# Graph network on eight cores: key tiles first, the heads' end reordered, the feed-forward's high and low parts dealt out anew

## What was changed

In the projection the key tiles come before the first query tile, the key weights are loaded between the second and third part of x, VectorE splits them before it takes the statistics of the second half of the tokens, and eight spare transposes stand where TensorE multiplied the bias columns. At the heads' end the last group is weighed like all others, in one call with four heads interleaved, and the sixth tile's output is projected ahead of it. In the feed-forward GpSimd no longer subtracts: VectorE makes all low parts, of w1 in two halves; the high part of every odd inner tile is rounded by ScalarE; and the following layers' weights are split between the additions of the output tiles, no longer between the second chunk's inner tiles.

```diff
     XQ = 4
-    SEQ = [("X", 0), ("X", 1), ("K", 0, 0), ("Q", 0, 0), ("X", 2), ("X", 3), ("K", 0, 1), ("K", 1, 0), ("K", 1, 1), ("Q", 1, 0),
+    SEQ = [("X", 0), ("X", 1), ("K", 0, 0), ("X", 2), ("X", 3), ("K", 0, 1), ("K", 1, 0), ("K", 1, 1), ("Q", 0, 0), ("Q", 1, 0),
...
                 sp.dma_start(x_tok[:, part, :], x_t[:, part, :]).then_inc(x_loaded[j], 16)
-            for i, w in ((1, wk), (0, wq), (2, wv)):
+                if j == XQ // 2 - 1:
+                    sp.dma_start(w_raw[1][:], wk.rearrange("(c p) n -> p c n", p=P)).then_inc(w_in[1], 16)
+            for i, w in ((0, wq), (2, wv)):
...
                             shift_columns(1)
-                            order_columns(1)
+                            keep_busy(8)
...
                 if tile == ("K", 0, 0):
+                    order_columns(1)
+                if tile == ("X", 3):
...
                     shift_columns(0)
-                if tile == ("Q", 0, 0):
+                if tile == ("K", 1, 0):
...
             dve.tensor_copy(col[:], ps_c[:, 0:4 * DC].rearrange("p (i c) -> p i c", i=4)).then_inc(col_made, 1)
-            statistics(1)
             dve.wait_ge(col_made, 1)
-            dve.tensor_scalar(q_gain[:], col[:, 0, :], SCALE, None, ALU.mult).then_inc(gain_made, 1)
-            for c in range(DC):
-                dve.tensor_copy(shift_wide[:, c, :], col[:, 1, c:c + 1].to_broadcast([P, P])).then_inc(wide_made, 1)
-            dve.wait_ge(gain_made, 1)
...
             low_weights(1)
+            statistics(1)
+            dve.tensor_scalar(q_gain[:], col[:, 0, :], SCALE, None, ALU.mult).then_inc(gain_made, 1)
...
                     sum_columns(1)
+                    dve.wait_ge(gain_made, 1)
...
                     bias_columns(1)
+                if tile == ("K", 0, 1):
                     low_weights(0)
-                if tile == ("Q", 0, 0):
                     sum_columns(0)
+                if tile == ("K", 1, 0):
+                    high_weights(2)
+                if tile == ("K", 1, 1):
+                    low_weights(2)
                     bias_columns(0)
-                if tile == ("X", 2):
-                    high_weights(2)
-                if tile == ("K", 0, 1):
-                    low_weights(2)
+                    for c in range(DC):
+                        dve.tensor_copy(shift_wide[:, c, :], col[:, 1, c:c + 1].to_broadcast([P, P])).then_inc(wide_made, 1)
...
+        TURN_ATT = [H - 1] * (T - 1) + [H - 2]
...
             slots += [("turn", n, 0), ("turn", n, 1)]
-            slots += [("raw", g - 1)] * (g > 0 and h == 5) + [("out", g - 2)] * (g > 1 and h == 1) + [("att", g - 1)] * (g > 0 and h == 7)
+            slots += [("raw", g - 1)] * (g > 0 and h == 5) + [("out", g - 2)] * (g > 1 and h == 1) + [("att", g - 1)] * (g > 0 and h == TURN_ATT[g])
...
                     att_high(g - 2)
+                if n == LAST:
+                    att_high(T - 2)
...
                     first_norm.normalise(act, h - H // 2)
-            att_high(T - 2)
...
                 if hg == NG - 1:
-                    mm.then_inc(group_out, 1)
-            def weigh_last(n):
-                pe.wait_ge(evac_a, n + 1)
-                pe.wait_ge(evac_d, n + 1)
-                r = n % GROUP
-                for c in range(T):
-                    mm = pe.matmul(ps_o[HD * r:HD * r + HD, (T - 1) % 2, NG - 1, :], v[:, c, H - GROUP + r, :],
-                                   probT[n // GROUP % 2][:, r, c, :], start=(c == 0), stop=(c == T - 1))
-                if n == LAST:
...
                     project(g - 2)
-                if GROUP <= n < LAST and n % GROUP == GROUP - 1:
+                if n >= GROUP and n % GROUP == GROUP - 1 and n < LAST or n == LAST - 1:
                     weigh(n // GROUP - 1)
-                if n == LAST - 2:
-                    weigh(n // GROUP - 1)
-                if n >= LAST - 2:
-                    weigh_last(n - 1)
-                if g > 0 and h == 7:
+                if g > 0 and h == TURN_ATT[g]:
                     turn_att(g - 1)
-            weigh_last(LAST)
             project(T - 2)
+            weigh(STEPS // GROUP - 1)
...
                     att_low(g - 2)
+                if n == LAST:
+                    att_low(T - 2)
...
                     first_norm.aggregate(dve)
-            att_low(T - 2)
...
-        names = ("w_part w1_high w_split w2_high w2_split z_full zT_made zT_high zT_low h_full h_gelu h_high h_low_d h_low_p "
+        w1_half = [slice(k * FW // 2, (k + 1) * FW // 2) for k in range(2)]
+        names = ("w_part w1_high w1_split w2_high w2_split z_full zT_made zT_high zT_low h_full h_gelu h_high_a h_high_d h_low "
                  "stat_part stats_done rstd_part rstd_done z_done res_done out_full x_done")
-        (w_part, w1_high, w_split, w2_high, w2_split, z_full, zT_made, zT_high, zT_low, h_full, h_gelu, h_high, h_low_d, h_low_p,
+        (w_part, w1_high, w1_split, w2_high, w2_split, z_full, zT_made, zT_high, zT_low, h_full, h_gelu, h_high_a, h_high_d, h_low,
...
-            pool.wait_ge(w1_high, 1)
-            pool.tensor_tensor(w1_lo[:], w1_raw, w1_hi[:].bitcast(F32), ALU.subtract).then_inc(w_split, 1)
+            pool.wait_ge(h_low, 1)
             residual(0)
-            for c in range(NC):
-                for f in range(1, FT, 2):
-                    pool.wait_ge(h_high, FT * c + f + 1)
-                    pool.tensor_tensor(h_lo[:, f, :], h[f % 2][:], h_hi[:, f, :].bitcast(F32), ALU.subtract).then_inc(h_low_p, 1)
-                    if f == 3 and c + 1 < NC:
-                        norm_consts(c + 1)
-                if c + 1 < NC:
-                    residual(c + 1)
+            for c in range(1, NC):
+                norm_consts(c)
+                residual(c)
...
             act.wait_ge(preload.loaded, preload.count)
-            act.activation(w1_hi[:], w1_raw, ACT.Identity).then_inc(w1_high, 1)
+            act.activation(w1_hi[:, :, w1_half[0]], w1_raw[:, :, w1_half[0]], ACT.Identity).then_inc(w1_high, 1)
             split_high(0)
+            act.activation(w1_hi[:, :, w1_half[1]], w1_raw[:, :, w1_half[1]], ACT.Identity).then_inc(w1_high, 1)
...
                     if n >= 2:
-                        act.wait_ge(h_low_p if f % 2 else h_low_d, n // 2)
+                        act.wait_ge(h_low, n - 1)
                     act.activation(h[f % 2][:], ps_h[f % 2][:], ACT.Gelu, bias=b1_col[:, f:f + 1]).then_inc(h_gelu, 1)
+                    if f % 2:
+                        act.wait_ge(h_gelu, n + 1)
+                        act.activation(h_hi[:, f, :], h[f % 2][:], ACT.Identity).then_inc(h_high_a, 1)
...
-            pe.wait_ge(w_split, 1)
...
                     n = FT * c + f
+                    if c == 0 and f * P % (FW // 2) == 0:
+                        pe.wait_ge(w1_split, f * P // (FW // 2) + 1)
...
-                            pe.wait_ge(h_low_p if f % 2 else h_low_d, FT // 2 * c + f // 2 + 1)
+                            pe.wait_ge(h_low, FT * c + f + 1)
...
-            def next_weights(f):
-                if f < following.pieces:
-                    following.vector(dve, f, ps_f)
-                if f == FT - 4:
-                    dve.tensor_copy(w_dir_parts[0][:], preload.w_dir).then_inc(w_part, 1)
-                if f == FT - 2:
-                    dve.wait_ge(w_part, 1)
-                    dve.tensor_tensor(w_dir_parts[1][:], preload.w_dir, w_dir_parts[0][:].bitcast(F32), ALU.subtract).then_inc(w_part, 1)
+            def low_w1(k):
+                dve.wait_ge(w1_high, k + 1)
+                dve.tensor_tensor(w1_lo[:, :, w1_half[k]], w1_raw[:, :, w1_half[k]], w1_hi[:, :, w1_half[k]].bitcast(F32), ALU.subtract)\
+                   .then_inc(w1_split, 1)
             dve.wait_ge(preload.loaded, preload.count)
+            low_w1(0)
             split_low(0)
+            low_w1(1)
...
-                    dve.wait_ge(h_gelu, FT * c + f + 1)
-                    dve.tensor_copy(h_hi[:, f, :], h[f % 2][:]).then_inc(h_high, 1)
-                    if f % 2 == 0:
-                        dve.wait_ge(h_high, FT * c + f + 1)
-                        dve.tensor_tensor(h_lo[:, f, :], h[f % 2][:], h_hi[:, f, :].bitcast(F32), ALU.subtract).then_inc(h_low_d, 1)
-                    if last:
-                        next_weights(f)
+                    n = FT * c + f
+                    if f % 2:
+                        dve.wait_ge(h_high_a, n // 2 + 1)
+                    else:
+                        dve.wait_ge(h_gelu, n + 1)
+                        dve.tensor_copy(h_hi[:, f, :], h[f % 2][:]).then_inc(h_high_d, 1)
+                        dve.wait_ge(h_high_d, n // 2 + 1)
+                    dve.tensor_tensor(h_lo[:, f, :], h[f % 2][:], h_hi[:, f, :].bitcast(F32), ALU.subtract).then_inc(h_low, 1)
...
                     dve.tensor_tensor(x_new[c][:, t, :], ps_o[t % 2][:, 0:D], x_c[c][:, t, :], ALU.add).then_inc(x_done, 1)
+                    if c == 0 and t == 1:
```

(10 more changed lines are left out.)

## What the kernel has to compute

```python
x = L0(x, adj)   # transformer layer, 8 heads of 32: x1 = x + softmax(q k / sqrt(32) + bias(adj)) v wo + bo
                 #   q, k, v = LN(x) @ w + b;  result x1 + gelu(LN(x1) @ w1 + b1) @ w2 + b2, inner width 1024
x = L1(adj, x)   # means over the neighbours of two edge kinds, a matmul, relu, residual, LN
x = L2(x, adj)   # masked attention with one head, projection, residual, LN
x = L3(x, adj)   # two more layers of masked attention, LN
```

## Baseline

| what | value |
|---|---|
| time, median of 3 runs | 519.01 us (517.99 to 519.04) |
| the profiled execution, all cores | 518.99 us; slowest core's span 517.2 us |
| busy share of the span | PE 89%, PEld 78%, DVE 70%, ACT 53%, POOL 36% |
| granted clock 9 to 15, 15 to 19, 19 to 26.5, 26.5 to 30, 30 to 48 us | 0.89, 0.50, 0.67, 0.61, 0.97 |
| PE busy in 15 to 19, 19 to 26.5, 26.5 to 30 us | 4.00, 5.18, 3.50 us |
| 512-column matmul of the projection, at 16.50 us and at 41.22 us | 0.63 and 0.39 us |
| granted clock 192 to 211, 211 to 224, 224 to 233, 233 to 246 us | 0.91, 0.87, 0.81, 1.00 |
| DMA share and rate, 30 to 48 us | 0.96, 195 GB/s |

### Profiler output for the unedited kernel

How to read it: one execution, slowest core, us unless ns; L and a number is a source line. 1 busy time by engine, 2 the same in 40 slices (tenths; PEclk the granted TensorE clock), 3 DMA queues, 4 the chain that set the end, 5 groups by cost and what they waited for, 6 DMA issues and landing times. The chain is left out here.

```text
span 517.2 us, 9803 instructions; the slowest of 8 cores (509.4 to 517.2 us)
## 1 busy us (share of the span) xinstructions
PE 461.9 (89%) x3780; PEld 404.3 (78%) x3780; DVE 360.0 (70%) x735; ACT 271.6 (53%) x465; POOL 183.9 (36%) x280
## 2 busy tenths in 40 slices
PE   6795999999999997789789986799998999999994
PEld 6683777878787886579687986689988899878984
DVE  4553889999999944854824788356885677667773
ACT  3321889898888855241216364243443355444551
POOL 3011032111011102360300377225676068822886
PEclk9688799999999998889999999799999999999999
DMA  7059911101128002000017550400000000000001
GB/s 222 13 121 208 191 42 42 43 2 42 42 71 248 24 1 31 1 0 2 0 13 268 199 204 0 124 0 1 1 0 2 2 1 0 1 1 1 22 22 41
DMA packets 17966, 29.08 MB, mean 56 GB/s; under 512 B 3448, under 2 KB 13056, under 8 KB 17920
## 3 DMA queue, kind: packets, MB, share of 16 engines
q1 hardware_dynamic: 17904, 28.46, 20.2%
q10 hardware_dynamic: 16, 0.00, 0.0%
HBM read 21.11 MB, written 1.05 MB: 43 GB/s over the span
## 5 line engine op out<-in xcount | busy, mean ns | idle before, releaser
L1516 DVE CUSTOM_DVE_ANT_0 heads_score<-heads_ps_s,bias_bias 128x1024 f32<-128x1024 f32 x64 | 77.8, 1217 | 13.0 <-PE heads_ps_s L1400 12.9
L1343 ACT ACTIVATE heads_prob<-heads_score,heads_row_min 128x1024 f32<-128x1024 f32 x64 | 73.5, 1149 | 18.7 <-DVE heads_row_min L1516 16.7
L1426 PEld LDWEIGHTS heads_ps_t<-ident,heads_prob 128*128 128x128 f32 x512 | 59.5, 143 | 21.2 <-ACT heads_prob L1343 8.2
L1426 PE MATMUL heads_ps_t<-ident,heads_prob 128*128 128x128 f32 x512 | 70.0, 280 | 5.4 <-DVE heads_attT_lo L1536 2.5
L374 PE MATMUL att_ps_o<-att_v_hi,att_prob_hi 128*128 128x258 f32 x192 | 56.3, 293 | 3.9 <-DVE att_y L552 2.1
L931 POOL TENSOR_TENSOR bias_bias<-bias_bias,bias_edges 128x1024 f32<-128x1024 f32 x8 | 19.1, 2386 | 109.4 <-DVE bias_bias L917 109.4
L344 ACT ACTIVATE att_prob<-att_ps_t 128x512 f32<-128x512 f32 x48 | 26.1, 596 | 56.1 <-PE att_ps_t L446 55.9
L275 POOL TENSOR_TENSOR att_prob_lo<-att_prob,att_prob_hi 128x256 fp32r<-128x256 f32 x48 | 34.9, 747 | 57.6 <-ACT att_prob_hi L349 57.6
L375 PE MATMUL att_ps_o<-att_v_lo,att_prob_hi 128*128 128x258 f32 x192 | 54.2, 282 | 0.0
L376 PE MATMUL att_ps_o<-att_v_hi,att_prob_lo 128*128 128x258 f32 x192 | 54.2, 282 | 0.0
L1400 PE MATMUL heads_ps_s<-k_stack,q_stack 96*128 96x512 f32 x128 | 47.2, 453 | 6.3 <-PEq L954 5.9
(11 more groups left out here) (319 smaller groups left out, 1194.9 us busy)
## 6 DMA issues: line engine op xcount, KB each, us to landing
bias_bias<-adj SPq DMA_DIRECT2D x8, 512.0 KB, 4.1
dir_adj_sb<-adj_turned SPq DMA_DIRECT2D x8, 512.0 KB, 4.4
mask<-adj SPq DMA_DIRECT2D x4, 1024.0 KB, 6.4
k_stack<-mask SPq DMA_DIRECT2D x6, 512.0 KB, 9.1
q_stack<-mask SPq DMA_DIRECT2D x6, 384.0 KB, 8.1
mask<-L_gnn_w SPq DMA_DIRECT2D x2, 1024.0 KB, 10.0
x_a<-x SPq DMA_DIRECT2D x4, 256.0 KB, 4.8
out<-x_a SPq DMA_DIRECT2D x8, 128.0 KB, 1.7
```

The costliest lines, as they stand in the source:

```text
L1343: act.activation(prob[n % 2][:], score[n % 3][:], ACT.Exp, bias=row_min[n % 3][:], scale=-1.0, accum_out=sums[g % 3][:, h:h + 1]).then_inc ...
L1426: mm = pe.transpose(bank("turn", n, k)[:, c * P:(c + 1) * P], prob[n % 2][:, at:at + P], ident[:])
L1516: dve.tensor_tensor_reduce(score[n % 3][:], ps_s[n % 2][:], bias.bias[g % 2][:], 1.0, 3.0e38, ALU.add, ALU.min, row_min[n % 3][:]).then_in ...
```

## On the chip

The kernel now needs 3.7% less time.

The changed kernel took 500.14 us (median of four runs; the kernel before beside it 519.02 us), a ratio of 0.9628 with a 95% interval of 0.9598 to 0.9658. One run of 507.1 us had one die at a lower granted clock; the ratio leaves it out. The profiled execution took 500.16 us, its slowest core's span 498.4 us against 517.2 us.

A forecast was written before the change was run, and what follows sets the result against it. TensorE was taken as busy for 89% of the span, with a barrier ending every stage, so savings reach the end. Projection 5 us, heads' end 3 and feed-forward 8 sum to 16 us: 503 us, range 497 to 510.

The forecast's parts named there:

- three stretches: Projection, heads' end and feed-forward, where TensorE waits or runs at half clock: 5, 3 and 8 us saved.
- The feed-forward was sized at 8 us: Feed-forward: GpSimd's subtraction off the first matmul's path and fewer gelu stalls in both chunks, 8 us saved.
- the 3.74 us wait: Feed-forward's start: GpSimd's 4.53 us subtraction held the first matmul back by 3.74 us; two VectorE halves take that off.
- VectorE was thought nearly full there: Feed-forward, first chunk: stalls shrink less than the second chunk's, for VectorE is nearly full; no size of its own.
- some of the low clock after the idle time: Feed-forward's start: removing the first matmul's wait also removes some low clock after it; no size of its own.
- most of 4 us: Feed-forward, second chunk: most of its 4 us of stalls go, where gelu waited for GpSimd's low parts.
- The projection was sized at 5 us: Projection: earlier key tile at full clock, shorter second-half wait, earlier copies into the stacks; 5 us saved, between 2 and 8.
- about 1.5 us sooner and at full clock: Projection: earlier key weights and spare transposes start the first key tile about 1.5 us sooner and at full clock.
- The 5.86 us between projection and first score: Projection's end: 5.86 us from last matmul to first score remain, since the second tile's bias is still made last.
- The heads' end was sized at 3 us: Heads' end: four calls, 7.6 us in all, become one of 1.95 us; after added waits, 3 us saved.
- 0.9 us in front of the last group: Heads' end: the last group now waits for a projection of about 0.9 us ahead of it, counted as a cost.
- The strongest way to the other side: Feed-forward loses 3 us to ScalarE and VectorE, projection gains nothing, heads' 3 us are spent: 521 us; slower: 0.04.

## Afterwards

### Why the prediction was right, and where it was wrong

It forecast 503 us, 16 us less, from three stretches; 500.14 us was measured, 18.9 us less.

**The main cause** is the feed-forward: 10.1 of the 19.4 us (mean of the cores' spans), shown by the kernel with only the old feed-forward put back, 510.05 us. GpSimd's subtractions held it up: that of w1, the first matmul's weights, held back the first inner tile, those of the odd inner tiles kept gelu waiting for 9.2 us on the slowest core, and each stretched VectorE's work beside it. With the odd low parts alone back on GpSimd the stage lost 3.5 us (0.5 of them ahead of the first inner tile, where more cores had a granted clock of 0.58), with w1's low part alone 2.3 us.

**The feed-forward was sized at 8 us and gave 10.1.** The mechanism was right; three terms were off.
- Ahead of the first inner tile only the 3.74 us wait was counted; 4.03 us went. Putting w1's subtraction back returned 2.64 us of them. The timelines put 1.30 of the other 1.39 us down to the residual addition, 2.80 us on GpSimd, which before had run beside VectorE's second subtraction for the turned tokens (zT, 1.99 us) and now runs later (0.69 us). The addition was not moved alone.
- The first chunk gained 2.79 us, though VectorE was thought nearly full there; 2.35 us came back with GpSimd's odd low parts. Gelu does wait for VectorE now, 2.9 us on the slowest core. The forecast had also booked "some of the low clock after the idle time": in this chunk the granted clock was 0.88 to 0.91 on all cores before and 1.00 after. It was 1.00 with the odd low parts back on GpSimd too, so the 2.35 us are not the clock's; the other 0.44 us were not taken apart.
- The second chunk gained 4.04 us, as forecast ("most of 4 us"), but not by GpSimd alone. With the odd low parts back on GpSimd it lost 0.83 us, with the following weights' splits back between the inner tiles 0.85 us. With both it lost 3.64 us in the mean of the cores: 2.7 us on three cores at full clock, which this chunk had in all other runs too, and 4.2 us on five, whose granted clock fell to 0.50 for a while after a wait for GpSimd. Each stretches the other: casts of 0.42 and 0.69 us took 1.26 and 1.78 us. At full clock 1.3 us of the 4.04 remain that neither explains; they go with ScalarE's rounding or with order, and that was not run alone.

The Trainium skill says (SBUF — State Buffer, Who interferes with whom) that VectorE and GpSimd share one pair of ports, that VectorE contends for it in a two-port mode or with two inputs in SBUF, and that whoever issues first holds it for the whole instruction while the other blocks. By that, the stretched instructions wait and are no slower in themselves; the trace nearly agrees, with 2.35 us for a GpSimd subtraction of 1.30 us that began with a VectorE subtraction of 1.22 us, 0.17 us less than both in turn.

**The projection was sized at 5 us and gave 4.7, for another reason than stated; that the size came out was luck.** The step that failed: the first key tile starts "about 1.5 us sooner and at full clock". It started 0.16 us sooner in the mean, and in five more kernels with this same projection between 0.02 us later and 0.72 us sooner (14.11 to 13.37 us, against 14.09). TensorE's wait for the bias columns ahead of it (2.91 us on the slowest core) did go, but others took its place. On three cores the tile waited for the low parts of the first tokens, which VectorE still makes only behind the key weights' split and the statistics of the second half. Core 4 of the changed kernel:

```profile
9.99 1.40 DVE L1170 BATCH_NORM_STATS2 proj_stats<-x_a 128x6 f32<-128x256 f32 x4
...
11.76 1.28 DVE L1236 TENSOR_TENSOR proj_zT_lo<-proj_ring,proj_zT_hi 128x512 fp32r<-128x512 f32 x2
...
13.19 0.47 PE L1079 MATMUL proj_ring<-proj_zT_hi,proj_w_hi 128*128 128x512 f32 x1 [0.58 <-DVE proj_zT_lo L1236]
```

On three others the clock was low (0.52 to 0.76 in 13 to 19 us); there the eight spare transposes took 1.95 us instead of 1.07, and the tile, which stands behind them, began at 14.70 to 15.57 us. These three and one more also had one of GpSimd's small operations for the normalisation constants take 1.06 or 1.07 us instead of 0.20, beside VectorE's subtraction of the key weights, which the change has moved there. Timeline of the slowest core, one of the three:

```profile
8.13 1.07 DVE L1186 TENSOR_TENSOR proj_w_lo<-proj_w_gain,proj_w_hi 128x512 fp32r<-128x512 f32 x1
...
8.21 1.06 POOL L1034 TENSOR_TENSOR proj_ln_c<-proj_mean_var,proj_ln_c 128x4 f32<-128x4 f32 x1
...
13.97 1.95 PE L1102 MATMUL proj_ring<-ident 128*128 128x128 f32 x8
```

In the five other kernels with this projection only one or two cores had the small operation so stretched, and the key tile began hardly sooner, so it is not the whole cause. None of these orders was undone in a run.

The gain came behind the first key tile: 33.34 us from there to the first score before, 28.81 after. TensorE ran the same matmuls there and two small ones more, but was busy for 21.6 us instead of 24.9 in the mean of the cores: 3.3 us are the granted clock, 0.80 to 0.87 in this stretch before and 0.84 to 0.99 after. The other 1.2 us are idle time, above all the wait for the second token half, 2.32 us before and 1.19 after on the slowest cores. In 13 to 19 us the clock had been 0.50 to 0.72 on every core (1.00 is the 2.4 GHz level, 0.50 the 1.2 GHz level), and was 0.90 or more on five cores after. Sixteen more spare transposes in the idle stretch ahead of the first token tile brought the heads no nearer (43.05 us against 42.74, in one run), so what sets the clock on the other three stays open. The 5.86 us between projection and first score stayed, as forecast.

**The heads' end was sized at 3 us and gave 4.0.** The mechanism was right: four calls of 1.91 us became one of 1.96. The price set against it was too high: the sixth tile's projection was booked as 0.9 us in front of the last group, but before it had stood on TensorE's path too, behind the last group. Another 0.4 us came early in the heads stage, which no term had. These sizes are read from the traces; no run undid this part.

**The strongest way to the other side**, VectorE and ScalarE becoming the slowest engines of the feed-forward and the clock staying at half through the key tiles, did not come: in the second chunk gelu waits only for TensorE, and the low clock stayed on three cores only.

### What to carry to other kernels

Before giving GpSimd a share of element-wise work, read how long VectorE's instructions take beside it: here two small loads that cost 0.8 us each alone cost 2.7 us together at the same clock, and 4.2 us where the clock fell after the wait. Look also at small GpSimd operations on the path, since VectorE work moved beside them can delay them by almost its whole length. And compare stretches over all cores, with the granted clock of each beside it: the slowest core of one trace had its first key tile later than that of the other, while the mean had hardly moved.

### What had not been expected of the hardware

A GpSimd operation on 128x4 elements, 0.20 us alone, took 1.06 us when it began 0.08 us after a VectorE subtraction of 1.07 us: a tiny operation pays for almost the whole large one. And the granted clock differed between cores that run the same program in the same execution: in 13 to 19 us it was 1.00 on four cores and 0.52 to 0.76 on three.
